# A new order of instructions on GpSimd, ScalarE and VectorE in a quantised cross product followed by a routed low-rank layer

**Trace summary.** One profiled execution on the slowest core, in us unless ns is written; L12 is line 12 of the kernel. 1 busy time (PEld: TensorE's weight loads), 2 busy tenths in 40 slices (PEclk: granted clock), 3 DMA queues, 4 the chain that ended last, 5 costly groups with the idle time before them and its releaser, 6 DMA issues.

```text
span 192.8 us, 2573 instructions
## 1 busy us (share of the span) xinstructions
PE 169.2 (88%) x946; PEld 88.8 (46%) x946; DVE 124.4 (65%) x276; ACT 74.5 (39%) x100; POOL 52.3 (27%) x118
## 2 busy tenths in 40 slices
PE   6839968755999859989599999999999999999993
PEld 3313434222445424636256556566466466466541
DVE  6994949699586799698390780780780870841821
ACT  3476394880099492651522222322322322320000
POOL 8008254815650000002608017026026031000000
PEclk9995899975699997999999999999999999999999
DMA  4999999999100000000020020020020020110121
GB/s 92 404 414 410 410 410 409 407 410 409 46 0 5 0 0 0 0 0 3 0 109 0 5 109 0 0 112 0 0 109 3 25 83 0 52 60 0 76 87 54
DMA packets 6779, 22.73 MB, mean 118 GB/s; under 512 B 880, under 2 KB 1136, under 8 KB 6768
## 3 DMA queue, kind: packets, MB, share of 16 engines
q1 hardware_dynamic: 6624, 22.58, 29.9%
q10 hardware_dynamic: 144, 0.00, 0.0%
HBM read 18.38 MB, written 4.19 MB: 117 GB/s over the span
## 4 chain that ended last, share of the span: by engine, by line
PE 61%; DVE 26%; issue 5%; POOL 5%; DVEq 0%; ACT 0%; POOLq 0%
PE ps L759 39%; PE ps L719 6%; PE ps L749 5%; DVE a L460 3%; PE ps L728 3%; DVE bnx L433 3%; DVE w_lo L528 2%; DVE bnx L431 2%; PE ps L710 2%; DVE xs L474 2%; DVE a L601 2%; PE ps L742 2%; PE ps L740 2%; PE ps L741 2%; POOL root L241 1%
## 5 line engine op out<-in xcount | busy, mean ns | idle before, releaser
L759 PE MATMUL ps<-w_hi,yt_hi 128*128 128x512 f16 x128 | 40.0, 384 | 2.7 <-DVE w_lo L528 2.7
L719 PE MATMUL ps<-a,a_t 128*128 128x512 f16 x128 | 36.4, 421 | 5.8 <-DVE a_t L467 5.8
L759 PE MATMUL ps<-w_lo,yt_hi 128*128 128x512 f16 x128 | 40.2, 386 | 0.0
L759 PE MATMUL ps<-w_hi,yt_lo 128*128 128x512 f16 x128 | 39.8, 383 | 0.0
L295 ACT ACTIVATE a<-stage,prm,inv_s 128x1024 uint8<-128x1024 f32 x16 | 19.5, 1240 | 12.1 <-DMA stage<-in_ctx_kv 11.9
L556 DVE MAX8 top<-ps 128x8 f32<-128x8 f32 x8 | 1.4, 175 | 34.7 <-PE ps L742 34.7
L719 PEld LDWEIGHTS ps<-a,a_t 128*128 128x128 f16 x128 | 12.7, 105 | 23.2 <-DVE a_t L467 8.7
L240 POOL TENSOR_SCALAR root<-mvy 128x1 f32<-128x1 f32 (+1 forms) x7 | 2.0, 281 | 77.0 <-DVE mvy L427 77.0
L345 ACT ACTIVATE y<-xs,y_bias,y_scale 128x1024 f32<-128x1024 f32 x8 | 9.9, 1239 | 33.0 <-POOL y_bias L263 33.0
L759 PEld LDWEIGHTS ps<-w_hi,yt_lo 128*128 128x128 f16 x128 | 12.7, 99 | 15.7 <-issue 1.1
L229 POOL TENSOR_TENSOR xs<-xs,corr 128x1024 f32<-128x1024 f32 x8 | 18.8, 2356 | 2.9 <-DVE xs L474 2.9
(11 more groups left out here) (127 smaller groups left out, 258.8 us busy)
## 6 DMA issues: line engine op xcount, KB each, us to landing
stage<-in_ctx_kv SPq DMA_DIRECT2D x16, 512.0 KB, 13.5
stage<-in_w_t SPq DMA_DIRECT2D x8, 512.0 KB, 11.9
xs<-in_x SPq DMA_DIRECT2D x7, 512.0 KB, 13.8
out_dram<-xs SPq DMA_DIRECT2D x7, 512.0 KB, 2.7
ar_raw<-in_ar_t SPq DMA_DIRECT2D x1, 544.0 KB, 15.8
xs<-in_x SPq DMA_DIRECT2D x2, 256.0 KB, 4.3
b_raw<-in_b_t SPq DMA_DIRECT2D x1, 512.0 KB, 11.2
bias_sb<-in_bias SPq DMA_DIRECT2D x1, 512.0 KB, 12.0
```

What stands on the lines that cost most here:

```text
L719: last = nc.tensor.matmul(ps[:, s1_bank(t) + h, :], a1_t[:, t % 4, k, :], a2[:, n, h * H:(h + 1) * H], start=k == 0, stop=k == K - 1)
L759: ins = nc.tensor.matmul(ps[:, OUT_BANK[p] + h, :], part, rhs[:, k, h * H:(h + 1) * H], start=k == 0 and part is hi and rhs is w_hi, stop= ...
```

**Starting point.**

| what | value |
|---|---|
| median of three runs | 193.57 us (192.82 to 194.88) |
| the profiled execution: its own time, its span | 194.76 us, 192.8 us |
| PE busy | 169.2 us, 88% |
| DVE busy | 124.4 us, 65% |
| ACT busy | 74.5 us, 39% |
| POOL busy | 52.3 us, 27% |
| chain that ended last, by engine | PE 61%, DVE 26%, issue 5%, POOL 5% |
| granted PE clock, mean of the execution | 0.947 |

**Task.**

```python
def fake_quant(x, scale, zp):                       # both operands of the first product
    q = clip(round(x / scale + zp), 0, 255)
    return (q - zp) * scale

x = x + matmul(fake_quant(layernorm(x)), fake_quant(ctx))        # x (2,512,1024), ctx (2,1024,1024)
y = layernorm(x)
logits = y @ W_router.T                                         # 8 experts
p, i = top_k(softmax(logits), 2);  p = p / sum(p)
combine = sum(one_hot(i, 8) * p[..., None], axis=1)
h = einsum('nd,erd->ner', y, A_stack) * combine[..., None]      # rank 16
out = x + y @ W_base.T + b_base + einsum('ner,eor->no', h, B_stack) * 2.0
```

**Modification.** Nothing is added or removed: the same instructions stand in another order on POOL, ACT and DVE, and the router product of tile 0 on PE is issued one slice later. On POOL the fill of `a2[:, 8:16]` stands ahead of the first `scale_x`, all but the last `scale_x` stand ahead of the first `add_corr`, which now waits for six quantised tiles; `add_corr(2)` and `(3)` stand together, and `add_corr(4)` waits until all of W is split. On ACT `make_corr(1)` and `make_y(0)` stand one or two peaks later or earlier. On DVE the copy of the identity stands first, several `statistics_x` and `statistics_y(2)` stand earlier, `take_a1t(4)` stands ahead of two `statistics_x`, `take_a1t(7)` behind the scale of W, and `split_ar` behind three slices of W.

```diff
@@ POOL
             fill(a1[:, 4:8, :]).then_inc(a1_rest_filled, 1)
+            fill(a2[:, 8:16, :]).then_inc(a2_filled, 1)
             pool.wait_ge(consts_ready, 1)
             scale_x(1, 2)
-            fill(a2[:, 8:16, :]).then_inc(a2_filled, 1)
             scale_x(2, 4)
+            scale_x(4, 6)
+            pool.wait_ge(x_quantised, 6)
             add_corr(0)
-            scale_x(4, 6)
             add_corr(1)
             scale_x(6, 8)
             scale_y(0, 2)
-            for t in range(2, T):
+            add_corr(2)
+            add_corr(3)
+            scale_y(2, 3)
+            pool.wait_ge(w_lo_ready, K)
+            add_corr(4)
+            scale_y(3, 4)
+            for t in range(5, T):
                 add_corr(t)
-                scale_y(t, t + 1)
+                scale_y(t - 1, t)
+            scale_y(T - 1, T)
@@ ACT
             peaks_ar()
-            peak_w(0)
-            peak_w(1)
-            peak_w(2)
+            for k in range(4):
+                peak_w(k)
+            make_corr(1)
+            peak_w(4)
             make_y(0)
-            peak_w(3)
-            make_corr(1)
-            for k in range(4, K):
+            for k in range(5, K):
                 peak_w(k)
@@ DVE
             dve.wait_ge(a1_filled, 2)
+            dve.wait_ge(ident_ready, 2)
+            nc.vector.tensor_copy(ident16[:, :], ident[:, :]).then_inc(ident16_ready, 1)
             statistics_x(0)
             scale_first_x()
             quantise_x(0)
-            dve.wait_ge(ident_ready, 2)
-            nc.vector.tensor_copy(ident16[:, :], ident[:, :]).then_inc(ident16_ready, 1)
             statistics_x(1)
             take_a1t(0)
+            statistics_x(2)
             quantise_x(1)
-            statistics_x(2)
             statistics_x(3)
             take_a1t(1)
+            sum_x1(0)
             quantise_x(2)
+            take_a1t(2)
             quantise_x(3)
-            sum_x1(0)
-            take_a1t(2)
             statistics_x(4)
...
             sum_x1(2)
+            take_a1t(4)
             statistics_x(6)
             statistics_x(7)
-            take_a1t(4)
             sum_x1(3)
...
             sum_x1(5)
-            take_a1t(7)
             peaks_w()
             scale_w()
+            take_a1t(7)
             sum_x1(6)
-            split_ar()
             split_first_yt()
             split_w(0)
             split_w(1)
             sum_x1(7)
             split_w(2)
+            split_ar()
             split_w(3)
...
             gate_tile(0)
             split_w(5)
+            statistics_y(2)
             split_w(6)
             split_w(7)
             split_b()
             split_yt(1)
             split_hct(0)
             add_bias(0)
-            statistics_y(2)
@@ PE
-                if k == 2:
+                if k == 3:
                     pe.wait_ge(x1_summed, T)
```

**Outcome.** The edit saved 3.6% of the run time.

The kernel after takes 186.35 us (median of 4 runs, 186.25 to 188.93), the kernel before 194.14 us beside it. The ratio is 0.964, with a 95% interval of 0.954 to 0.974: about 7.8 us faster. The profiled execution took 186.35 us, its span is 184.5 us; that of before was 192.8 us. Over all its executions on record, those beside the experiments too, the kernel before took 191.8 to 194.9 us, at a mean granted clock of 0.982 down to 0.947. Its profiled execution (194.76 us, 0.947) lies at the slow end of these, so that comparisons of the two traces show somewhat more of the clock than a typical execution would.

The account below looks back on a forecast made before the run. PE was taken as full from 100 us; before, it waits for VectorE, and VectorE for GpSimd. 6.8 + 3.0 + 2.2 - 2.4 - 1.4 = 8.2, plus about 1 us of clock: 9.2 us, 184.4 us, range 180.0 to 189.5.

Parts of the forecast that it names:

- The start of tile 4: Stage 1 on PE: tile 4's products start at about 38.5 instead of 45.3 us, losses included, 6.8 us gained.
- The copy of the identity matrix: VectorE, start of stage 1: the copy waits 1.5 us for the early fill, a loss inside the 6.8 us.
- The adds of tiles 0 and 1: GpSimd, stage 1: these adds hold off VectorE's taking of tile 4, a loss inside the 6.8 us.
- The clock: PE around tile 4: products ran at clock 0.54; without the pause most comes back, 3.0 us gained.
- The two adds side by side: GpSimd near 50 us: the adds of tiles 2 and 3 hold up about 2.4 us, a loss.
- 2.8 us of statistics: VectorE, stage 1: taking transposed tile 4 before two statistics, 1.4 us each, brings tile 4's products sooner, inside the 6.8 us.
- The fill: GpSimd, stage 1: moved early, it no longer holds a quantisation; 3.1 us from it, towards quantise 1 to 5 coming sooner.
- the stretch of the W splits: PE behind the first wide product: 1.4 us lost to statistics, about 1 us of clock gained.
- the split of the router weights: VectorE: this 1.4 us split leaves the way to the first wide product but returns behind it.
- the earlier statistics of tile 2: VectorE: they put 1.4 us ahead of the last W splits, for which PE waits, a loss.
- The wait for the gate: PE at tile 1: the 2.17 us wait behind a late make_y(2) goes, 2.2 us gained.
- The strongest way to slower: Back-to-back adds block VectorE's short copies 4.7 us twice, PE's clock falls in two places, near 197 us; slower 0.04.

Follow-up runs that it names:

- the later part of the change alone: Kernel after with POOL's order up to scale_x(6, 8) and VectorE's up to sum_x1(3) as before, everything later as after: 192.69 us, ratio 0.999.

**Why the prediction was right, and where a term was off.**

**Main cause.** The gain comes from stage 1. VectorE gets its scales sooner and isn't held by GpSimd's fill and adds while it quantises, so PE reaches the products of tile 4 at 36.95 instead of 45.33 us. GpSimd's and VectorE's new order up to there, put alone into the kernel before, took 187.02 us, ratio 0.967 (0.960 to 0.974); everything else of the change without it took 192.69 us, ratio 0.999 (0.995 to 1.003). The whole change has 0.964 (0.954 to 0.974). Within stage 1, putting the fill back behind the first scales (189.80 us) and letting the first two adds run among the quantisations again (189.04 us) each took part of the gain away. What the earlier statistics give by themselves no run shows. The direction and the place of the gain were forecast rightly, and 186.35 us lies in the range of 180.0 to 189.5, 2 us above the likeliest value of 184.4.

**How the terms came out.** Read from the two traces up to the gate of tile 1, the measured terms are 8.4 us to the start of tile 4, 1.3 us of clock, 2.2 us lost beside two adds, 1.7 us won on the way to the first wide product, 3.2 us lost in the splits of W, and 2.4 us for the gate: 8.4 us in all. The prediction had 6.8, 3.0, 2.4 lost, nothing, 0.4 lost and 2.2: 9.2 us. That the sums are so near is partly luck: tile 4 came 1.6 us better than forecast and the way to the first wide product 1.7 us, while the clock gave 1.7 us less and the splits of W cost 2.8 us more.

**The start of tile 4, forecast 6.8 us sooner, came 8.4 us sooner.** Two losses counted within that term hardly occurred. The copy of the identity matrix was to hold VectorE for 1.5 us beside the early fill. It did take 1.47 us, but the first statistics ran on beside it, and their last instruction began only 0.22 us later than before (8.81 against 8.59). The adds of tiles 0 and 1 were to hold the taking of tile 4 (VectorE's copy of the transposed tile out of PSUM); it took 0.74 us in the middle of them:

```profile
35.13 4.69 POOL L229 TENSOR_TENSOR xs<-xs,corr 128x1024 f32<-128x1024 f32 x2 [1.73 <-DVE a L467]
...
36.15 0.74 DVE L474 TENSOR_SCALAR a_t<-ps,con 128x1024 f16<-128x1024 f16 x1
```

**The clock, forecast to give back 3.0 us.** From the start of tile 4's products to that of tile 5's PE took 10.22 us before and 8.88 us after, of which 1.35 us is a new pause ahead of tile 5. The matmuls themselves were 2.7 us faster at full clock. So the size was right, but half of it was spent at once on a pause that the prediction didn't have. Its cause is VectorE's own list: the taking of tile 5 stands behind four statistics, a sum and two quantisations, which ran without a gap from 36.81 us on. The scales for these quantisations, which GpSimd makes behind two adds, were ready at 43.15 us, 0.5 us before VectorE came to them:

```profile
42.88 0.27 POOL L254 TENSOR_SCALAR q_bias<-root,prm 128x2 f32<-128x2 f32 x1 [0.18 <-POOL root L253]
...
43.62 1.49 DVE L467 TENSOR_SCALAR a<-xs,q_scale,q_bias 128x1024 uint8<-128x1024 f32 x2
45.02 0.75 DVE L474 TENSOR_SCALAR a_t<-ps,con 128x1024 f16<-128x1024 f16 x1
```

**The two adds side by side, forecast to cost 2.4 us.** PE's lead over the kernel before is 9.72 us at the products of tile 5 and 7.50 us at the next fixed point, the transposing of y of tile 0: 2.2 us lost. A tiny instruction of VectorE that this transposing waits for took 2.37 us beside the adds. With one of the adds moved away it took 0.17 us, the pause was gone, and the kernel took 184.85 us, ratio 0.955, which shows it. This hold also covers what comes ahead of it. With the taking of tile 4 put back behind two statistics, tile 4 started 2.7 us later and part of it ran at the low clock, yet the span grew by 0.3 us. That term of the sum, 2.8 us of statistics, was thus nearly free in the finished kernel.

**The fill, forecast to give 3.1 us.** Put back, it lengthened the quantisation by 3.15 us but moved the next statistics by 2.2 us and tile 4 by 1.86 us only: without the hold VectorE would have idled 0.74 us there for tile 3 of x to land. In the profiled execution the clock then fell behind a later pause, and the median was 189.80 us, 3.5 us above the kernel after. In that execution the fill's own share is 1.9 us and the rest is clock.

**The mis-sized step: the stretch of the W splits.** This is PE's way from the first wide product to the router product of tile 1, in which VectorE makes the low f16 parts of W. The prediction had 1 us of clock gained and 1.4 us of statistics lost there, 0.4 us in all; the split of the router weights was to move into it from ahead of the first wide product, at no price. The stretch grew from 17.48 to 20.69 us, 3.2 us. VectorE sets its length: from the first low part of W to the low part of the gated product it took 17.3 us before and 20.5 after. That is 1.44 us for the earlier statistics of tile 2, 1.40 us for the router split that now lies inside, and 0.4 us of idle time ahead of the gate; the clock gained on PE gave nothing, as PE waited for VectorE all the same. Two of the instructions that came in, in VectorE's timeline of the kernel after (the router split, and the first of the statistics):

```profile
65.39 1.48 DVE L515 SCALAR_TENSOR_TENSOR ar_lo<-ar_raw,scale,ar_hi 128x1024 f16<-128x1024 f32 x2
...
74.79 0.69 DVE L432 BATCH_NORM_STATS2 bny<-xs 128x6 f32<-128x512 f32 x1
```

The kernel with everything but stage 1's order shows the same 3.2 us. PE's waits for the low parts of W, in the view of waits of the kernel after (us in total, times, longest):

```profile
PE ps L766 <- DVE w_lo L535: 4.7, 4, 1.8
```

Before it was 2.7 us in two waits. On the other side, the router split and the earlier statistics did what they were for. From the transposing of y of tile 0 to the first wide product PE took 10.36 us before and 8.67 after: pauses of 2.20 and 0.77 us went, one of 1.25 us came ahead of the last products of stage 1. The wait for the gate, forecast at 2.2 us, gave 2.4 us. Set against 3.2 us lost, these 4.1 us leave 0.9 us, and the ratio of 0.999 of the kernel without stage 1's order can't tell that from nothing.

**The strongest way to slower did not come about.** It was that the adds block VectorE's short copies, PE pauses anew, its clock falls in two places and the time ends near 197 us. The block and the pauses came, but PE kept its full clock behind the new pauses of 1.35 and 2.06 us in the profiled execution. It is a real risk all the same: with the fill put back, the clock did fall behind such a pause, of 2.05 us. One of the four executions of the kernel after took 188.93 us at a mean clock of 0.973, the others 186.3 us at 0.981; it has no trace, so where its clock fell isn't shown.

The Trainium skill, page "SBUF — State Buffer", section "Who interferes with whom", calls the port pair shared by VectorE and GpSimd an exclusive lock, held for the whole instruction of whoever comes first. The traces agree in both directions: a quantisation of 3.47 instead of 1.54 us behind an add, and an add of 2.91 instead of 2.36 us behind a quantisation. By the Trainium skill, page "VectorE: DVE Perf Modes", section "Why PSUM operands drop a tier", an operand in PSUM keeps VectorE out of the modes that use both ports; that agrees with the 0.74 us of the taking of tile 4 beside the adds, and would have mended the forecast of that hold.

**What to carry to other kernels.**

On an engine with a fixed order, start helper work (scales, statistics) in the pieces where its consumer idles, and put the helper engine's long elementwise work where the other engine's instructions read PSUM (0.74 and 1.24 us in the middle of two adds, as without them) or take statistics (0.69 us), not beside its short casts and `tensor_scalar` from SBUF, which stand on a chain. Before moving an instruction out of a wait, ask which engine sets the length of the stretch where it lands: here 2.8 us of VectorE work moved into a stretch that VectorE bounded came back one for one. And an early gain is only worth what the next hold lets through; when the taking of tile 4 was put back, the pair of adds hid 2.2 of the 2.5 us by which tile 5 came later.

**What the hardware did that was not expected.**

- A tiny instruction can be held as long as a large one. A `tensor_scalar` of 128x2 f32 took 2.37 us beside two adds and 0.17 us without; a cast of 128x8 took 2.20 us. In the kernel before, a `tensor_scalar` of 128x1 took its usual 0.21 us in the middle of an add.
- The holding goes the other way as well. GpSimd's add of tile 4, begun 0.18 us behind a VectorE instruction with two tiles of SBUF as operands, took 3.33 us instead of 2.35, and the first tiny instruction of the scale of tile 2 took 1.15 us instead of 0.23 beside the splits of W. From the timelines of VectorE and GpSimd of the kernel after:

```profile
81.34 1.29 DVE L592 SCALAR_TENSOR_TENSOR xs<-xs,row_term,bias_sb 128x1024 f32<-128x1024 f32 x1
...
81.52 3.33 POOL L229 TENSOR_TENSOR xs<-xs,corr 128x1024 f32<-128x1024 f32 x1
```

- The identity cast, held for 1.47 us by a fill, let the statistics behind it go on; the quantisation of 1024 elements per partition, held by the same fill where it stands later, did not (the statistics behind it started at its end).
- The same pause has not always the same price. PE paused for 2.06 us in the kernel after and kept its clock; for 2.05 us with the fill put back, and its clock fell to 0.50 (1.2 GHz). With the adds among the quantisations again it fell behind one pause of 2.06 us and not behind a later one of 2.04 us. With stage 1's order alone it fell behind the 2.2 us gate wait, where the kernel before had kept it. The length of the low clock varies too, at tile 4 from 2.9 us (with the taking of tile 4 put back) and 3.3 us (with the later part of the change alone) to 5.6 us (before), as these rows of PE by stretch show (busy, clock, DMA share, GB/s), of the kernel before and of the kernel with the later part alone:

```profile
48.00:50.00 2.00, 2.00 (x6) 0.50 0.39 152
50.00:52.00 2.00, 2.00 (x8) 0.72 0.00 0
```

```profile
48.00:50.00 2.00, 2.00 (x10) 0.88 0.16 61
50.00:52.00 2.00, 2.00 (x17) 1.00 0.00 0
```

- The Trainium skill, page "TensorE: Matmul & The Clock Gate", section "What's actually happening", gives 1.2 and 2.4 GHz as the clock's two levels. The rows agree: a pair of 512-column matmuls is 0.86 us apart from the next at 0.50, and 0.43 us at 1.00. Why one pause of 2.05 us lowers the clock and another doesn't, these runs leave open.
